# The last items of an eight-core GRU kernel: another order for the counts, the measures and the outputs

## The chip, the cores and the metric

The kernel runs on the 8 cores of one Trainium2 chip. Every core runs the same program; the four batch rows lie on the even cores, and the odd ones work on zeros. The time of an execution is that of its slowest core, in microseconds (us). The kernel before took 249.45 us as the median of three executions (248.80 to 249.81). The profiled execution, from which all rows come, took 248.82 us; the span of its slowest core, core 6, is 247.1 us, and the other 1.72 us lie around it.

## The reference

For each batch row `x` is 512 steps of 512 values. A first layer adds a residual and a normalised copy of `x`, and a GRU then runs over the result:

```
def cell(h, x):
    gi = x @ W_ih + b_ih
    gh = h @ W_hh + b_hh
    r = sigmoid(i_r + h_r);  z = sigmoid(i_z + h_z)
    n = tanh(i_n + r * h_n)
    h_new = (1.0 - z) * n + z * h
out = x1 + all h_new
```

The output is the first layer's result `x1` plus all states.

## The kernel before

The GRU is not run step by step. It is iterated: one sweep takes the states of the sweep before at all 512 steps, computes the gates for all of them as large matmuls, and then solves the linear recurrence `h = z*h + (1-z)*n` with a scan along time. There are 12 sweeps (one on the input, five coarse, one in the middle, four fine, one final).

A sweep has 8 items: 4 chunks of 128 state channels, times 2 segments of 256 steps. Items are numbered through all sweeps, 0 to 95; the final sweep is items 88 to 95. Its order is `ORDER`, so items 92 and 93 are chunks 2 and 3 of the first segment, and items 94 and 95 the same chunks of the second.

One item goes through the engines like this (lines of the kernel before):

- PE: the matmuls of the three gates into PSUM (L820).
- ACT: the sigmoid of the reset gate (L398), the two sigmoids of the update gate (L410, L411), and later the tanh (L429).
- DVE: the reset product (L605) and the tanh's argument (L611), which are the "sums" of an item; later the scan (L633).
- POOL: the addend `(1-z)*n` of the scan (L311).

In the final sweep a check is added to each item. It finds out whether the iteration has settled: POOL subtracts the old states from the new (`movement`, L333), ACT squares that (`squared`, L450), and DVE counts the values under a bound (`settled`, L650). ACT also measures how far the states are from those of the middle sweep (`far`, L440). At the end PE adds all counts (L847), and DVE makes a flag of them (L674, L676). Two buffers are used in turn: the difference of item i waits for the square of item i-2, and that square for the count of item i-2.

The output has four quarters of 128 steps. For each, PE transposes the states of the four chunks (L840), DVE adds `x1` (L656, `output`), and SP stores 256 KB (L282). Quarters 0 and 1 need the scan of item 93, quarters 2 and 3 that of item 95. Between the two groups of transposes PE runs dummy matmuls on a blank tile (`warm`, L686), whose number is the last entry of `WARM`. The transposes are fp32, 128x128 each.

After the flag, all engines meet at a barrier, each loads the flag (L852), and a branch jumps over the repeat, which is there for states that have not settled. SP then waits for the four stores.

What sets the order: each engine runs its instructions in the order in which they are issued. `steps` sorts all pairs of item and step by a slot, item number plus a lag that is written by hand for each step and kind of sweep. The lags of the final sweep are the third numbers of each group in these calls, on ACT and DVE:

```
for i, step in steps((1, 1.3, 1.2, 1.3), (1.6, 2.15, 1.75, 1.3), (2.2, 2.65, 1.95, 2.2), ...
for i, step in steps((0.3, 1, 1.6, 1), (0.75, 1.45, 1.3, 1.3), (2.35, 3.15, 2.95, 2.3), ...
    if i == last and step in (1, 2):
        output(step - 1)
```

On DVE the outputs are put in by hand: quarter 0 ahead of the sums of item 95, quarter 1 ahead of its scan, quarters 2 and 3 behind it.

Of the kernel before, what the change touches and what calls it, by code (L numbers as in the profile page):

```python
# [37 lines left out]
Z_BANKS = 5  # L38
WEIGHTS_LOW = 2.0 ** 11
FAR = 2.0 ** -12  # L40
WARM = (14, 2, 3, 9, 11, 7, 28)
SETTLED = 2.0 ** -17
GATE_R, GATE_Z, GATE_N, GATES = 0, 1, 2, 3
INPUT, COARSE, MID, FINE, FINAL = "input", "coarse", "mid", "fine", "final"
# [3 lines left out]
def cond_resid_gru(nc, x, h0, q, rms_w, wkT, woT, ln_g, ln_b, w_ih, w_hh, b_ih, b_hh, out):  # L48
    T, D = x.shape
    C = D // P  # L50
    N = T // P
    SEGS = 2
# [4 lines left out]
    TOTAL = ITEMS * len(SWEEPS)  # L57
    assert C == 4 and N == 4 and PER == 2 and T // SUM_BLOCKS * PER == P

    with ExitStack() as ctx:  # L60
# [126 lines left out]
        def kind(i):  # L187
            return SWEEPS[i // ITEMS]
# [49 lines left out]
        def steps(*lags):  # L238

            order = []
            for n, (coarse, mid, fine, whole) in enumerate(lags):
                slot = -1.0
                for i in range(TOTAL):

                    slot = max(i + {COARSE: coarse, MID: mid, INPUT: whole}.get(kind(i), fine), slot + 1e-4)
                    order.append((slot, i, n))
            return [(i, n) for _, i, n in sorted(order)]
# [17 lines left out]
        with nc.Block() as block:  # L267
# [73 lines left out]
            def _(act):  # L341
# [26 lines left out]
                def x1_out(n):  # L368
                    act.wait_ge(x1_turned, n + 1)
                    act.copy(x1T[:, :, n * P:n * P + P], turn_banks[n][:]  # L370
                             .rearrange("p (c t) -> p c t", c=C)).then_inc(x1T_ready, 1)
# [80 lines left out]
                def low_weights_scaled(h):  # L452

                    act.wait_ge(whh_diff_ready, h + 1)
                    act.activation(whh_low[:, h, :], whh_diff[h % 2][:, 0:GATE_N, :], ACT.Copy, scale=WEIGHTS_LOW)
                    act.activation(whh_low_n[h // 2][:, h % 2, :], whh_diff[h % 2][:, GATE_N, :], ACT.Copy,
                                   scale=WEIGHTS_LOW).then_inc(whh_low_ready, 1)

                for i, step in steps((1, 1.3, 1.2, 1.3), (1.6, 2.15, 1.75, 1.3), (2.2, 2.65, 1.95, 2.2),
                                    (2.4, 1.85, 5.3, 2.9), (4.2, 4.55, 4.3, 3.85), (0, -0.35, -0.2, 0)):  # L460
                    (reset_gate, update_gate, tanh, far, squared, seed)[step](i)
                    if step != 2:
                        continue
                    if 3 <= i < 3 + C:
                        low_weights_scaled(i - 3)
                    if i == 0:
                        for n in range(N // SEGS, N):
                            x1_out(n)
                    elif i <= C:

                        act.wait_ge(whh_in, 16 * C)
                        act.copy(whh16[:, i - 1, :], whh_sb[:, i - 1, :]).then_inc(whh16_ready, 1)

            @block.vector
            def _(dve):
# [138 lines left out]
                def low_weights_made(h):  # L614

                    dve.wait_ge(whh16_ready, h + 1)
                    dve.wait_ge(x1_ready, N)
                    if h >= 2:
                        dve.wait_ge(whh_low_ready, h - 1)
                    for g in range(GATES):  # L620
                        last = dve.tensor_tensor(whh_diff[h % 2][:, g, :], whh_sb[:, h, g * D:g * D + D],
                                                 whh16[:, h, g * D:g * D + D], ALU.subtract)
                    last.then_inc(whh_diff_ready, 1)
# [21 lines left out]
                def settled(i):  # L645

                    if kind(i) == FINAL:
                        m = i % ITEMS
                        dve.wait_ge(sq_ready, m + 1)
                        dve.tensor_scalar(still[:, m % 2, :], moved2[:, m % 2, :], SETTLED * SETTLED, None, ALU.is_le,  # L650
                                          ALU.add, accum_out=still_n[:, m:m + 1]).then_inc(still_ready, 1)

                def output(n):

                    dve.wait_ge(out_turned, n + 1)
                    dve.tensor_tensor(o_sb[:, n, :], x1[:, n, :], out_banks[n][:], ALU.add).then_inc(out_ready, 1)  # L656

                last = TOTAL - 1
                for i, step in steps((0.3, 1, 1.6, 1), (0.75, 1.45, 1.3, 1.3), (2.35, 3.15, 2.95, 2.3),
                                    (1.25, 1.85, 1.45, 1.8), (2.87, 3.18, 2.73, 4.35), (5, 5.35, 5, 4.4)):  # L660
                    if i == last and step in (1, 2):

                        output(step - 1)
                    (preactivations, reset_product, recurrence, argument, small_states, settled)[step](i)
                    if step == 2 and i < 2 + C:
                        if 2 <= i:
                            low_weights_made(i - 2)
                    if i == last and step == 2:
                        for n in range(N // SEGS, N):
                            output(n)  # L670
                dve.wait_ge(far_ready, ITEMS)
                dve.tensor_scalar(still_n[:, ITEMS:2 * ITEMS], far_n[:], FAR, None, ALU.is_le).then_inc(far_within, 1)
                dve.wait_ge(still_sum, 1)
# [6 lines left out]
            def _(pe):  # L680
                pe.wait_ge(warm_ready, 1)

                def warm(n, place=p_rn[0]):

                    for _ in range(n):
                        pe.matmul(place[:, 0:L], blank[:, 0:P], blank[:], start=True, stop=True)  # L686


                warm(WARM[0])
                pe.wait_ge(consts, 4)  # L690
# [15 lines left out]
                pe.matmul(y_banks[1][:], ident[:], x_sb[:, 1, :], start=True, stop=False)  # L706
                warm(WARM[1])
                pe.wait_ge(br_ready, 1)
# [21 lines left out]
                for n in range(2):  # L730
                    pe.matmul(y_banks[n][:], exp_rows[:], values[:], start=False, stop=True).then_inc(proj_done, 1)
                    warm(WARM[2 + n], p_z[0])
                pe.wait_ge(key_sq, 1)
                pe.wait_ge(key_dot, 1)
                pe.matmul(p_x[1][:], exp_rows[:], values[:], start=True, stop=True).then_inc(proj_done, 1)
                warm(WARM[4])

                def turn_x1(n):
                    pe.wait_ge(x1_ready, n + 1)
                    if n == 2:  # L740
                        pe.wait_ge(x1T_ready, n - 1)
                    for c in range(C):
                        last = pe.transpose(turn_banks[n][:, c * P:c * P + P], x1[:, n, c * P:c * P + P], ident[:])
                    last.then_inc(x1_turned, 1)
# [80 lines left out]
                for n in range(N // SEGS):  # L825
                    turn_x1(n)
                    warm(WARM[5])
                for i in range(TOTAL):
# [5 lines left out]
                for n in range(N):  # L834
                    if n == N // SEGS:
                        warm(WARM[6], p_rn[0])
                    if n % 2 == 0:
# [15 lines left out]
        with nc.If(unsettled != 0):  # L853
# [4 lines left out]
            step, step_sq, step_still = x1T[:, 0, :], x1T[:, 1, :], x1T[:, 2, :]  # L858
# [134 lines left out]
```

## Time and profile before

| what | before |
|---|---|
| median of three executions | 249.45 us (248.80 to 249.81) |
| profiled execution | 248.82 us |
| its span, slowest core | 247.1 us (others 243.3 to 246.6) |
| PE busy | 237.4 us (96%) |
| DVE busy | 187.0 us (76%) |
| ACT busy | 171.6 us (69%) |
| POOL busy | 117.4 us (48%) |
| last matmul of a sweep ends | about 237 us |

The table's busy times are means over the whole span. PE fills it up to 237 us, where the matmuls of item 95 end. The last 10 us are another stage: there PE has only transposes and dummies, and the work goes from engine to engine. What is asked of the profile in that stage is which wait ends last.

### The profile page before, as it was taken

The numbers are of one execution on the slowest core, as the hardware profiler recorded it, in microseconds if no ns is written. First come the engines' busy times: TensorE is split into PE (matmuls) and PEld (weight loads), VectorE is DVE, ScalarE is ACT, GpSimd is POOL, SyncE is SP. The second block draws the span as 40 slices with busy tenths as digits, with TensorE's granted clock in tenths as the row PEclk, the third lists the DMA queues.
The fourth block names the chain that finished last, engine by engine and source line by source line (L and its number), as shares of the span: only waits on it lengthen the run. The fifth ranks groups of instructions, "written<-read, shape, count | busy, mean of one in ns | idle before, by whom it ended". The sixth has DMA issues, their size and how long they took to land.

```text
span 247.1 us, 5243 instructions; the slowest of 8 cores (243.3 to 247.1 us)
## 1 busy us (share of the span) xinstructions
PE 237.4 (96%) x1744; PEld 188.5 (76%) x1744; DVE 187.0 (76%) x412; ACT 171.6 (69%) x503; POOL 117.4 (48%) x170
## 2 busy tenths in 40 slices
PE   8899999999999999999999999987999999999992
PEld 3222388888888888888888888866888888888781
DVE  1144665336676999999999989877888888888885
ACT  2016042464886887777777768896888888898982
POOL 1000000231232444444444429998767777677971
PEclk9998589999999999999999999999999999999998
DMA  6999920000000000000000000000000000000013
GB/s 134 304 348 338 323 92 0 0 3 0 1 0 0 3 0 4 1 4 0 3 0 3 1 1 3 0 3 0 1 4 0 3 1 4 0 3 0 0 48 127
DMA packets 3087, 10.87 MB, mean 44 GB/s; under 512 B 738, under 2 KB 738, under 8 KB 2804
## 3 DMA queue, kind: packets, MB, share of 16 engines
q1 hardware_dynamic: 2592, 10.49, 13.1%
q8 instruction: 14, 0.23, 0.4%
q10 hardware_dynamic: 468, 0.05, 0.2%
q14 instruction: 13, 0.11, 0.1%
HBM read 9.49 MB, written 1.05 MB: 43 GB/s over the span
## 4 chain that ended last, share of the span: by engine, by line
PE 72%; DVE 13%; ACT 5%; issue 4%; DMA 3%; POOL 3%; SPq 1%; ACTq 0%; POOLq 0%; DVEq 0%
PE p_rn L820 24%; PE p_z L820 11%; PE p_rn L790 11%; PE p_z L790 6%; DMA x_sb<-x 3%; PE p_rn L811 3%; PE p_rn L809 3%; DVE p_rn L602 2%; DVE p_rn L611 2%; DVE h L633 2%; PE p_rn L686 2%; PE p_rn L802 2%; PE p_z L802 1%; PE p_z L711 1%; ACT y L394 1%
## 5 line engine op out<-in xcount | busy, mean ns | idle before, releaser
L311 POOL TENSOR_TENSOR add<-wo_sb,x_sb 128x256 f32<-128x256 f32 x96 | 69.8, 727 | 69.7 <-ACT x_sb L429 51.8
L820 PE MATMUL p_rn<-d,whh 128*128 128x256 f16 x320 | 56.0, 273 | 2.8 <-POOL d L321 2.8
L820 PE MATMUL p_rn<-h,whh 128*128 128x256 f16 x320 | 54.8, 273 | 0.0
L429 ACT ACTIVATE x_sb<-p_rn 128x256 f32<-128x256 f32 x96 | 36.7, 382 | 12.3 <-DVE p_rn L599 4.4
L820 PE MATMUL p_z<-d,whh 128*128 128x256 f16 x160 | 43.6, 272 | 0.0
L820 PE MATMUL p_z<-h,whh 128*128 128x256 f16 x160 | 43.6, 272 | 0.0
L398 ACT ACTIVATE wk_sb<-p_rn 128x256 f32<-128x256 f32 x80 | 30.7, 384 | 14.8 <-PE p_rn L820 14.3
L611 DVE TENSOR_TENSOR p_rn<-p_rn,gi 128x256 f32<-128x256 f32 x88 | 38.0, 431 | 2.8
L820 PEld LDWEIGHTS p_rn<-d,whh 128*128 128x128 f16 x320 | 29.6, 98 | 11.4 <-POOL d L321 8.1
L633 DVE TENSOR_TENSOR_SCAN h<-p_z,h,add 128x256 f16<-128x256 f32 x48 | 35.8, 745 | 0.1
L820 PEld LDWEIGHTS p_rn<-h,whh 128*128 128x128 f16 x320 | 31.0, 98 | 4.2 <-DVE h L633 0.3
L411 ACT ACTIVATE p_z<-p_z 128x256 f32<-128x256 f32 x80 | 32.0, 400 | 0.0
L633 DVE TENSOR_TENSOR_SCAN h_cur<-p_z,h_cur,add 128x256 f32<-128x256 f32 x40 | 29.7, 741 | 2.0 <-POOL add L311 2.0
L410 ACT ACTIVATE wo_sb<-p_z 128x256 f32<-128x256 f32 x80 | 30.9, 386 | 0.0
L295 POOL CAST gi_sb<-gi 128x512 f16<-128x512 f32 x8 | 4.9, 609 | 53.5 <-DVE gi L578 53.5
L790 PE MATMUL p_rn<-x1T,wih_sb 128*128 128x256 f32 x128 | 29.0, 380 | 0.0
L321 POOL TENSOR_TENSOR d<-h_cur,h 128x256 f16<-128x256 f32 x40 | 26.9, 673 | 0.6 <-DVE h_cur L633 0.4
L790 PEld LDWEIGHTS p_rn<-x1T,wih_sb 128*128 128x128 f32 x128 | 24.2, 190 | 3.4 <-issue 0.2
L605 DVE TENSOR_TENSOR p_rn<-p_rn,wk_sb 128x256 f32<-128x256 f32 x40 | 17.2, 431 | 9.7 <-ACT wk_sb L398 9.3
L602 DVE SCALAR_TENSOR_TENSOR p_rn<-p_rn,bhh_sb,wk_sb 128x256 f32<-128x256 f32 x48 | 22.6, 471 | 2.5 <-ACT y L394 2.2
L811 PE MATMUL p_rn<-wih_sb,ident 128*128 128x256 f16 x80 | 19.6, 273 | 0.0
L809 PE MATMUL p_rn<-wih_sb,ident 128*128 128x256 f16 x80 | 19.6, 272 | 0.0
(155 smaller groups left out, 392.5 us busy)
## 6 DMA issues: line engine op xcount, KB each, us to landing
wih_sb<-w_ih SPq DMA_DIRECT2D x4, 768.0 KB, 16.1
whh_sb<-w_hh SPq DMA_DIRECT2D x4, 768.0 KB, 22.6
x_sb<-x SPq DMA_DIRECT2D x4, 256.0 KB, 4.7
wk_sb<-wkT SPq DMA_DIRECT2D x1, 1024.0 KB, 9.6
wo_sb<-woT SPq DMA_DIRECT2D x1, 1024.0 KB, 12.4
out<-xb SPq DMA_DIRECT2D x4, 256.0 KB, 2.1
norm_rows<-ln_b ACTq DMA_DIRECT2D x1, 2.0 KB
norm_rows<-ln_g ACTq DMA_DIRECT2D x1, 2.0 KB
```

The costliest lines, as they stand in the source:

```text
L311: pool.tensor_tensor(add[:, i % SLOTS, :], zc[:, i % SLOTS, :], nt[:, i % SLOTS, :], ALU.mult).then_inc(add_ready, 1)
L398: act.activation(rs[:, i % SLOTS, :], products_r(i), ACT.Sigmoid).then_inc(r_ready, 1)
L410: act.activation(zc[:, i % SLOTS, :], pre, ACT.Sigmoid, scale=-1.0)
L411: act.activation(update(i), pre, ACT.Sigmoid).then_inc(z_ready, 1)
L429: act.activation(nt[:, i % SLOTS, :], products_n(i), ACT.Tanh).then_inc(n_ready, 1)
L602: dve.scalar_tensor_tensor(out=products_n(i), in0=products_n(i), scalar=b_n, in1=r, op0=ALU.add, op1=ALU.mult).then_inc(rhn_ready, 1)
L611: dve.tensor_tensor(products_n(i), products_n(i), gi[:, chunk(i), GATE_N, seg(i)], ALU.add).then_inc(npre_ready, 1)
L633: dve.tensor_tensor_scan(states[:, chunk(i), s.start + 1:s.stop + 1], update(i), add[:, i % SLOTS, :], states[:, chunk(i), s.start:s.start ...
L790: last = pe.matmul(places[g], wih_sb[:, h, columns(g)], x1T[:, h, s], start=(h == 0 and g != GATE_N), stop=(h == C - 1), skip_group_check= ...
L809: pe.matmul(places[g], ident16[:], base_high[:, c, KEPT[g], s], start=(g != GATE_N), stop=False, skip_group_check=True)
L811: pe.matmul(places[g], ident16[:], base_low[:, c, KEPT[g], s], start=False, stop=False, skip_group_check=True)
L820: last = pe.matmul(places[g], whh16[:, h, columns(g)], states_of(i, h)[:, h, s], start=False, stop=(n == C - 1), skip_group_check=True)
```

## The change

The change touches three places, all at the end of the final sweep.

```
-WARM = (14, 2, 3, 9, 11, 7, 28)
+WARM = (14, 2, 3, 9, 11, 7, 18)
...
+                    if i >= TOTAL - 3 and step in (3, 4):
+                        continue
                     (reset_gate, update_gate, tanh, far, squared, seed)[step](i)
...
+                for i in range(TOTAL - 3, TOTAL):
+                    far(i)
+                    squared(i)
...
-                    if i == last and step in (1, 2):
-
-                        output(step - 1)
+                    if i == last and step == 2:
+                        output(0)
+                    if i > last - 3 and step == 5:
+                        continue
                     (preactivations, reset_product, recurrence, argument, small_states, settled)[step](i)
...
                     if i == last and step == 2:
-                        for n in range(N // SEGS, N):
-                            output(n)
+                        output(1)
+                        settled(last - 2)
+                        settled(last - 1)
+                        output(2)
+                        output(3)
+                        settled(last)
```

There are 18 dummy matmuls in place of 28. The instructions on ACT, DVE and POOL stay the same in number and shape; POOL's order is not touched. Lines below the first insertion shift by 3 to 10.

DVE, from the count of item 91 to the end. `xb` is the output tile, `p_z1`, `p_z2`, `p_rn0` and `p_rn1` the transposed quarters 0 to 3; `x1T` holds squares and counts; `p_rn2` is the bank of item 95. Before:

```order
L650 TENSOR_SCALAR x1T,still_n<-x1T 128x256 [waits sq_ready]
L656 TENSOR_TENSOR xb<-x1,p_z1 128x512 [waits out_turned]
L605 TENSOR_TENSOR p_rn2<-p_rn2,wk_sb 128x256 [waits r_ready]
L611 TENSOR_TENSOR p_rn2<-p_rn2,gi 128x256 [waits rhn_ready]
L633 SCALAR_TENSOR_TENSOR h_fin<-p_z4,h_fin,add 128x256 [waits h_ready,add_ready]
L650 TENSOR_SCALAR x1T,still_n<-x1T 128x256 [waits sq_ready]
L656 TENSOR_TENSOR xb<-x1,p_z2 128x512 [waits out_turned]
L633 SCALAR_TENSOR_TENSOR h_fin<-p_z0,h_fin,add 128x256 [waits h_ready,add_ready]
L656 TENSOR_TENSOR xb<-x1,p_rn0 128x512 [waits out_turned]
L656 TENSOR_TENSOR xb<-x1,p_rn1 128x512 [waits out_turned]
L650 TENSOR_SCALAR x1T,still_n<-x1T 128x256 [waits sq_ready] x3
```

The same place on DVE in the changed kernel:

```order
L655 TENSOR_SCALAR x1T,still_n<-x1T 128x256 [waits sq_ready]
L610 TENSOR_TENSOR p_rn2<-p_rn2,wk_sb 128x256 [waits r_ready]
L616 TENSOR_TENSOR p_rn2<-p_rn2,gi 128x256 [waits rhn_ready]
L638 SCALAR_TENSOR_TENSOR h_fin<-p_z4,h_fin,add 128x256 [waits h_ready,add_ready]
L655 TENSOR_SCALAR x1T,still_n<-x1T 128x256 [waits sq_ready]
L661 TENSOR_TENSOR xb<-x1,p_z1 128x512 [waits out_turned]
L638 SCALAR_TENSOR_TENSOR h_fin<-p_z0,h_fin,add 128x256 [waits h_ready,add_ready]
L661 TENSOR_TENSOR xb<-x1,p_z2 128x512 [waits out_turned]
L655 TENSOR_SCALAR x1T,still_n<-x1T 128x256 [waits sq_ready] x2
L661 TENSOR_TENSOR xb<-x1,p_rn0 128x512 [waits out_turned]
L661 TENSOR_TENSOR xb<-x1,p_rn1 128x512 [waits out_turned]
L655 TENSOR_SCALAR x1T,still_n<-x1T 128x256 [waits sq_ready]
```

The two sums of item 95 now stand ahead of quarter 0, quarter 0 stands behind the scan of item 94, quarter 1 behind the scan of item 95, and two of the three last counts stand ahead of quarters 2 and 3.

ACT, from the last tanh to the end; `far_sq` is the measure, `x1T` the square. Before:

```order
L429 ACTIVATE x_sb<-p_rn2 128x256 [waits add_ready,npre_ready]
L440 ACTIVATE far_sq,far_n<-d16_1 128x256 [waits far_ready]
L450 ACTIVATE x1T<-x1T 128x256 [waits still_ready,moved_ready]
L440 ACTIVATE far_sq,far_n<-d16_1 128x256 [waits far_ready]
L450 ACTIVATE x1T<-x1T 128x256 [waits still_ready,moved_ready]
L440 ACTIVATE far_sq,far_n<-d16_1 128x256 [waits far_ready]
L450 ACTIVATE x1T<-x1T 128x256 [waits still_ready,moved_ready]
L440 ACTIVATE far_sq,far_n<-d16_1 128x256 [waits far_ready]
```

The same place on ACT in the changed kernel:

```order
L429 ACTIVATE x_sb<-p_rn2 128x256 [waits add_ready,npre_ready]
L440 ACTIVATE far_sq,far_n<-d16_1 128x256 [waits far_ready] x2
L450 ACTIVATE x1T<-x1T 128x256 [waits still_ready,moved_ready]
L440 ACTIVATE far_sq,far_n<-d16_1 128x256 [waits far_ready]
L450 ACTIVATE x1T<-x1T 128x256 [waits still_ready,moved_ready]
L440 ACTIVATE far_sq,far_n<-d16_1 128x256 [waits far_ready]
L450 ACTIVATE x1T<-x1T 128x256 [waits still_ready,moved_ready]
```

All of these stood behind the last tanh already. The measure of each of the last three items now stands ahead of its square, and the last instruction of ACT is the square of item 95.

## Rows read from the trace of the kernel before

**Rows 1.** Chain that ended last, core 6: start us, us, what.

```profile
244.07 0.42 ACT x1T L450
```

**Rows 2.** Timeline, DVE: start us, us, instruction, [idle before <- releaser].

```profile
237.05 0.39 DVE L650 TENSOR_SCALAR_CACHE_REDUCE x1T<-x1T 128x256 f32<-128x256 f32 x1
...
237.88 0.69 DVE L656 TENSOR_TENSOR xb<-x,p_z 128x512 f32<-128x512 f32 x1 [0.43 <-PE p_z L840]
238.49 0.42 DVE L605 TENSOR_TENSOR p_rn<-p_rn,wk_sb 128x256 f32<-128x256 f32 x1
238.95 0.43 DVE L611 TENSOR_TENSOR p_rn<-p_rn,gi 128x256 f32<-128x256 f32 x1
239.29 0.74 DVE L633 TENSOR_TENSOR_SCAN h_fin<-p_z,h_fin,add 128x256 f32<-128x256 f32 x1
239.95 0.39 DVE L650 TENSOR_SCALAR_CACHE_REDUCE x1T<-x1T 128x256 f32<-128x256 f32 x1
...
240.26 0.68 DVE L656 TENSOR_TENSOR xb<-x,p_z 128x512 f32<-128x512 f32 x1
240.86 0.74 DVE L633 TENSOR_TENSOR_SCAN h_fin<-p_z,h_fin,add 128x256 f32<-128x256 f32 x1
242.36 1.28 DVE L656 TENSOR_TENSOR xb<-x,p_rn 128x512 f32<-128x512 f32 x2 [0.75 <-PE p_rn L840]
243.56 0.41 DVE L650 TENSOR_SCALAR_CACHE_REDUCE x1T<-x1T 128x256 f32<-128x256 f32 x1
...
243.90 0.41 DVE L650 TENSOR_SCALAR_CACHE_REDUCE x1T<-x1T 128x256 f32<-128x256 f32 x1
...
244.52 0.42 DVE L650 TENSOR_SCALAR_CACHE_REDUCE x1T<-x1T 128x256 f32<-128x256 f32 x1 [0.20 <-ACT x1T L450]
...
245.69 0.14 DVE L676 TENSOR_SCALAR flag<-still_all 1x1 int32<-1x1 f32 x1
```

**Rows 3.** Timeline, ACT, from the last reset gate.

```profile
236.94 0.43 ACT L398 ACTIVATE wk_sb<-p_rn 128x256 f32<-128x256 f32 x1
...
238.17 0.45 ACT L411 ACTIVATE p_z<-p_z 128x256 f32<-128x256 f32 x1
239.41 0.38 ACT L429 ACTIVATE x_sb<-p_rn 128x256 f32<-128x256 f32 x1 [0.79 <-DVE p_rn L611]
239.69 0.41 ACT L440 ACTIVATE far_sq<-d 128x256 f32<-128x256 f16 x1
...
240.09 0.41 ACT L450 ACTIVATE x1T<-x1T 128x256 f32<-128x256 f32 x1
```

**Rows 4.** Timeline, POOL, the last two addends and differences.

```profile
237.18 0.73 POOL L311 TENSOR_TENSOR add<-wo_sb,x_sb 128x256 f32<-128x256 f32 x1 [0.41 <-ACT x_sb L429]
...
239.88 0.73 POOL L311 TENSOR_TENSOR add<-wo_sb,x_sb 128x256 f32<-128x256 f32 x1 [1.28 <-ACT x_sb L429]
240.56 0.74 POOL L333 TENSOR_TENSOR x1T<-h_fin,h_cur 128x256 f32<-128x256 f32 x1
241.69 0.73 POOL L333 TENSOR_TENSOR x1T<-h_fin,h_cur 128x256 f32<-128x256 f32 x1 [0.39 <-DVE h_fin L633]
```

**Rows 5.** Timeline, PE, after the last matmul of the sweep.

```profile
237.19 1.09 PE L840 MATMUL p_z<-ident,h_fin 128*128 128x128 f32 x8 [0.29 <-DVE h_fin L633]
238.12 3.22 PE L686 MATMUL p_rn<-blank 128*128 128x256 f16 x28
241.66 1.09 PE L840 MATMUL p_rn<-ident,h_fin 128*128 128x128 f32 x8 [0.33 <-DVE h_fin L633]
```

**Rows 6.** A stretch: PE, PEld, DVE, ACT, POOL busy, granted clock, DMA share, GB/s.

```profile
241.60:242.70 1.10, 1.03 (x8) 0.86 (x8) 0.35 (x2) 0.55 (x3) 0.73 (x1) 1.00 0.64 238
```

**Rows 7.** Instructions of line 957: durations ns, first and last start us.

```profile
L957 SPq EVENT_SEMAPHORE  x1: 17/17/17, 247.1 to 247.1; - x1
```

**Rows 8.** Timeline, SP: the last store is issued.

```profile
243.67 0.33 SPq L282 DMA_DIRECT2D out<-xb  x1
```

**Rows 9.** Line 282: the four stores from issue to landing.

```profile
DMA to landing us min/median/max: 2.0/2.1/2.1
```

## The prediction

> **What bounds the kernel now.** I read three views: the chain of waits for what ends the span, then the timelines of the engines in the last 10 us for who waits for whom, then the instructions of the last line for the margin that the stores have. The chain ends over the check, not over the output: the square of item 95 on ACT is a link in it [rows 1], and behind it come the last count and the flag on DVE. So a shift of the last count shifts the end of the span.
>
> Three things are to be seen in DVE's timeline [rows 2]. It waits 0.43 us for the transposes of quarter 0, up to 237.88. The two sums of item 95 stand behind that wait and behind the output, and start at 238.49. After the last scan (240.86) it waits 0.75 us for the transposes of quarters 2 and 3, and only behind those two outputs come three counts; the last of them waits a further 0.20 us for ACT.
>
> The sums could have been earlier: the reset gate of item 95 is done at 236.94 + 0.43 = 237.37, and ACT then idles 0.79 us before the last tanh, waiting for the sum [rows 3].
>
> **The change part by part.** All times are those of core 6. A pace is the distance of two starts in the rows.
>
> *The sums ahead of quarter 0.* DVE's count that starts at 237.05 gives way 0.31 us later (239.95 to 240.26 is that pace), so DVE is free at 237.36, and the reset gate is there at 237.37. With 0.02 us to start, the first sum begins at 237.39 in place of 238.49: 1.10 earlier. The second comes 0.46 later, at 237.85, and ends at 238.28. The scan of item 94 follows 0.34 later, at 238.19; its addend ends at 237.18 + 0.73 = 237.91 on POOL [rows 4], so it doesn't wait.
>
> *The last tanh.* It needs the sum (238.28) and ACT. ACT's second sigmoid starts at 238.17, and its pace is 0.28 (tanh to measure, 239.41 to 239.69) [rows 3], so the tanh starts at 238.45, not at 239.41: 0.96 earlier, and no longer the full 1.10, as ACT is now the later one. It takes 0.38 to 0.45 us (the two durations of ACT in these rows); with the longer one it ends at 238.90. POOL's addend starts 0.09 behind it, as before (239.79 to 239.88), at 238.99, and ends at 239.72. POOL is free by then: its difference of item 93 started right behind the addend at 237.18.
>
> *Quarter 0 and the last scan.* The scan of item 94 at 238.19, the count of item 92 at 238.85 (pace 0.66), quarter 0 at 239.16 (0.31), and DVE is free at 239.76 (0.60, from 240.26 to 240.86). The addend is there at 239.72, so the last scan starts at 239.76 in place of 240.86: 1.10 earlier. Quarter 0 moves from 237.88 to 239.16; nothing waits for its store but the end.
>
> *Quarter 1 and the two counts.* Before, quarter 1 stood ahead of the last scan and DVE idled 0.75 us behind it. Now quarter 1 (0.60) and two counts (0.34 and 0.31) lie in that place. The scan gives way at 240.42, quarter 1 at 241.02, the first count at 241.36, the second at 241.67. Quarter 2 starts at 241.67 and quarter 3 at 242.27, which ends at 242.95. The last count starts at 242.87; before it started at 244.52. That is 1.65 us earlier: 1.10 from the scan, and 0.55 for the rest.
>
> Each wait that now stands in this row is covered:
> - the transposes start 0.06 behind the scan's end (241.60 to 241.66), so at 240.56, and the first four are read 0.70 later (241.66 to 242.36), at 241.26; DVE comes at 241.67. All eight end 1.09 behind their start [rows 5], at 241.65; quarter 3 comes at 242.27.
> - the square of item 93: behind the tanh come two measures, 0.28 + 0.40 + 0.40 after 238.45, so it starts at 239.53 and ends by 239.95; its count is at 241.02.
> - the square of item 94 needs POOL's difference, which starts 0.68 behind the addend (239.88 to 240.56) and takes 0.74, so it ends at 240.41; the square ends at about 240.86, and its count is at 241.36. This margin, 0.50 us, is the smallest in front of the outputs.
> - the square of item 95 needs the count of item 93: 0.51 behind that count's start as before (243.56 to 244.07) is 241.53, and it ends at 241.95. POOL's last difference (scan's end at 240.50, then 0.09 and 0.73) is done at 241.32. The last count comes at 242.87, so the 0.20 us wait and the idle 1.9 us of ACT are gone.
>
> *The measures behind the tanh.* The same instructions in the same stretch; each square of items 93 and 94 comes one measure (0.40) later than it would. I cost this at nothing, as the margins above hold with it. Without that cover it would cost the 0.40.
>
> *Ten dummies fewer.* 28 took 3.22 us, 0.115 each [rows 5]; 18 end at about 240.2, ahead of the transposes at 240.56. With 28 they would end at 241.34 and the first four transposes at about 242.0, 0.35 behind DVE's 241.67. So the cut saves nothing against the kernel before, but the new order needs it. What it may cost is the clock: the last eight transposes ran at a granted clock of 1.00, which is 2.4 GHz [rows 6], 0.3 us behind dummies, and the new gap is as long. At half the clock they take at most twice 1.09 us, end at 242.74, and hold quarter 3 back by 0.47. I take nothing, the row's own level, and keep 0.47 for the range.
>
> *Does the flag or a store end the span?* SP reaches its wait for the stores at 247.1 [rows 7]. The last store is issued 0.03 behind quarter 3's end, at 243.67 [rows 8], and lands 2.1 us later [rows 9], at 245.8: 1.3 us to spare. Quarter 3 gains only 243.64 - 242.95 = 0.69. So the store lands at 245.1, and SP comes at 247.1 - 1.65 = 245.45. The flag still ends the span, with 0.35 to spare.
>
> *DVE's counts beside POOL.* POOL's addend at 239.88 lay wholly beside a count of DVE (239.95, 0.39 us) and took 0.73, as long as the one at 237.18, beside most of which no count ran [rows 2, 4]. So I add nothing where the new addend (238.99) starts beside the count of item 92 (238.85); the other bound is that it stands still for what is left of that count, 238.85 + 0.39 - 238.99 = 0.25. The Trainium skill (Perfetto Trace Analysis, Optimizing Scalar/DVE Operations) speaks for that bound: POOL and DVE share a read port of SBUF, it says, and a DVE operation in a two-port mode locks it. By the rule the gain would be 0.25 smaller, by the row it is not.
>
> **Sum.** 248.82 - 1.65 = 247.17 for an execution like the profiled one, which was at the low end of the three runs (248.80 to 249.81). Against their median: 249.45 - 1.65 = 247.80, or 0.66% less.
>
> **The rivals.** About 0.5% (1.25 us) is what a measurement of this kernel can tell from no change.
>
> - *The stores end the span.* For it: quarters 2 and 3 gain only 0.69, as two counts went ahead of them, and the margin shrinks from 1.3 to 0.35. Against: it would need a landing 0.35 us later than the 2.1 seen, and the four lie between 2.0 and 2.1. If the stores bound in full, the gain is 0.69: 248.76.
> - *Part of the gain is lost.* The clock falls ahead of the transposes (0.47), or the last scan is late by a tanh or an addend that takes longer. For it: four engines now follow each other within 0.05 us at the last scan. The gain is then 0.9 to 1.4, and the time about 248.3.
> - *POOL's addend stands still beside the count of item 92.* 0.25 us, all of it on the path: the gain is 1.40, the time 248.05. Against it are the two addends of equal length. The Trainium skill's shared port, named above, would make it so.
> - *The counts hold the outputs: slower.* The place is the count of item 94, behind which quarters 2 and 3 and the last count now queue on DVE. It decides against the change when the square of item 94 ends later than 241.36 + 1.65 = 243.0. For it: the chain tanh, addend, difference, square runs over three engines and two buffers, and before, ACT sat 1.9 us in that loop. If both counts had to wait for a full round, 0.73 (POOL) + 0.41 (ACT) + 0.41 (DVE) each, it is 3.1 us: 249.45 - 1.65 + 3.1 = 250.9. Against: by the rows the square is there 0.5 us early, and DVE has 1.2 us of other work between the scan and the counts.
>
> **How the numbers follow.** The forecast gets 0.72, the stores 0.08, the lost part 0.12, the still addend 0.03, the held outputs 0.05. With a gain of 1.65 and medians that move by some 0.4 (the spread of the three runs), the forecast lies beyond 1.25 about five times in six: 0.60 faster, 0.12 within. The stores lie within. Of the lost part and the still addend a third is faster (0.05), the rest within. Of the held outputs 0.03 is slower. That makes 0.65 faster, 0.32 within and 0.03 slower. The range goes from 247.0 (the forecast and the spread of the runs below it) to 248.8, which takes in the lost part and the stores.
>
> **What would show it.** In the profile after: the sums of item 95 start 0.02 behind the last reset gate; the last tanh starts one pace behind the second sigmoid; DVE has no idle time over 0.1 us from there to the last count; the last scan is about 1.1 and the last count about 1.65 earlier, measured from the count of item 91; SP's last wait is no longer than before. I am wrong if DVE waits for a square or for PE in front of quarter 2, or if SP ends behind the last landing.

## The result, and the profile after

| what | before | after |
|---|---|---|
| median of six executions, same chip | 249.26 us | 247.17 us (246.60 to 247.51) |
| ratio after to before | | 0.9906 (0.9881 to 0.9931) |
| profiled execution | 248.82 us | 246.73 us |
| its span, slowest core | 247.1 us (core 6) | 245.1 us (core 2) |
| count of item 91 to the end of the span | 10.04 to 10.06 us on all cores | 8.44 or 8.45 us on six cores, 8.35 on two |

By the ratio the kernel became 0.94% faster; the two medians differ by 2.09 us, which is 0.84%. One of the six executions of before, 253.07 us, fell in a slower state, and the ratio, like all comparisons of times below, leaves out executions in that state. Forecast were 0.66% and 1.65 us: the right side, but too small, as the ratio forecast (0.9934) lies just above the interval. The last line of the table is the one to compare first. It measures the changed stage alone, from the same event in both kernels, and it gives 1.61 us. So the stage moved nearly as the sum said, and some 0.5 us came from elsewhere.

The page of the changed kernel begins with the span and the busy time of each engine, and has the granted clock in 40 slices:

```profile
span 245.1 us, 5223 instructions; the slowest of 8 cores (240.9 to 245.1 us)
PE 236.2 (96%) x1734; PEld 187.5 (77%) x1734; DVE 186.7 (76%) x412; ACT 171.5 (70%) x503; POOL 117.4 (48%) x170
PEclk9979679999999999999999999999999999999999
```

Against the table of before, the busy times changed by at most 1.2 us (PE, ten dummies fewer), although the kernel is 2 us faster. The gain is in waits, and busy shares don't show it. The clock row has another thing to keep in mind: the 7, the 6 and the 7 in the first six slices, on this core, between 12 and 37 us into the span.

The chain of waits of core 2 (start us, us, what), from the scan of item 94 to the flag:

```profile
237.81 0.74 DVE h_fin L638
238.55 0.32 DVE x1T L655 x2
238.87 0.60 DVE xb L661
239.47 0.66 DVE h_fin L638
240.13 0.58 DVE xb L661
240.71 0.68 DVE x1T L655 x4
241.39 1.20 DVE xb L661 x2
242.59 0.34 DVE x1T L655 x2
242.92 0.09 DVE still_n L682
...
243.59 0.14 DVE flag L686
```

Each piece down to the ninth starts where the one before it ends. DVE no longer waits for anybody between the scan of item 94 and the counts' sum; ACT's square of item 95, a link of the chain before [rows 1], is gone from it. From 237.81 to the ninth piece this stretch is bound by the length of DVE's own work.

DVE's timeline has the same in starts, to be held against [rows 2]:

```profile
236.65 0.39 DVE L655 TENSOR_SCALAR_CACHE_REDUCE x1T<-x1T 128x256 f32<-128x256 f32 x1
...
237.00 0.43 DVE L610 TENSOR_TENSOR p_rn<-p_rn,wk_sb 128x256 f32<-128x256 f32 x1
...
238.47 0.39 DVE L655 TENSOR_SCALAR_CACHE_REDUCE x1T<-x1T 128x256 f32<-128x256 f32 x1
...
239.39 0.74 DVE L638 TENSOR_TENSOR_SCAN h_fin<-p_z,h_fin,add 128x256 f32<-128x256 f32 x1
240.05 0.66 DVE L661 TENSOR_TENSOR xb<-x,p_z 128x512 f32<-128x512 f32 x1
...
241.30 1.28 DVE L661 TENSOR_TENSOR xb<-x,p_rn 128x512 f32<-128x512 f32 x2
242.50 0.41 DVE L655 TENSOR_SCALAR_CACHE_REDUCE x1T<-x1T 128x256 f32<-128x256 f32 x1
```

None of these lines carries a bracket with an idle time; before there were three, 0.43, 0.75 and 0.20 us. The other engines in the same stretch, the tanh and the last square on ACT, the last addend and difference on POOL, dummies and transposes on PE:

```profile
237.72 2.13 PE L696 MATMUL p_rn<-blank 128*128 128x256 f16 x18
...
238.07 0.45 ACT L429 ACTIVATE x_sb<-p_rn 128x256 f32<-128x256 f32 x1
...
238.60 0.73 POOL L311 TENSOR_TENSOR add<-wo_sb,x_sb 128x256 f32<-128x256 f32 x1 [0.40 <-ACT x_sb L429]
...
240.19 1.09 PE L850 MATMUL p_rn<-ident,h_fin 128*128 128x128 f32 x8 [0.34 <-DVE h_fin L638]
240.21 0.73 POOL L333 TENSOR_TENSOR x1T<-h_fin,h_cur 128x256 f32<-128x256 f32 x1 [0.20 <-DVE h_fin L638]
...
241.14 0.42 ACT L450 ACTIVATE x1T<-x1T 128x256 f32<-128x256 f32 x1 [0.28 <-DVE x1T L655]
```

The waits that are left are here: PE waits 0.34 us for the scan, as long as before (0.33 [rows 5]), POOL 0.20 in place of 0.39 [rows 4], and ACT 0.28 where it idled 1.9 us. None of it holds DVE any longer. Measured from the count of item 91 (237.05 before, 236.65 after), the steps are:

| step | before | forecast | after |
|---|---|---|---|
| first sum of item 95 | +1.44 | +0.34 | +0.35 |
| last tanh | +2.36 | +1.40 | +1.42 |
| last addend | +2.83 | +1.94 | +1.95 |
| last scan | +3.81 | +2.71 | +2.74 |
| quarter 2 | +5.31 | +4.62 | +4.65 |
| last count | +7.47 | +5.82 | +5.85 |

At the end of the span stand SP's load of the flag and its last wait (durations ns, first and last start us), and the landings of the four stores:

```profile
L862 SPq TENSOR_LOAD <-flag x1: 462/462/462, 244.0 to 244.0; - x1
...
L967 PEldq COMPARE_BRANCH  x1: 353/353/353, 244.7 to 244.7; - x1
...
L967 SPq EVENT_SEMAPHORE  x1: 17/17/17, 245.0 to 245.0; - x1
```

```profile
DMA to landing us min/median/max: 2.0/2.1/2.3
```

SP's last wait takes the same 17 ns as before [rows 7], so the flag and the branch still end the span, not the stores. The store issued at 242.61 lands at 244.71, and SP comes to that wait at 244.99. But within the branch the end has passed from SP to PE, as PE's last instruction of that line shows on core 6 before and on core 0 after:

```profile
L957 PEldq COMPARE_BRANCH  x1: 344/344/344, 246.7 to 246.7; - x1
...
L967 PEldq COMPARE_BRANCH  x1: 450/450/450, 243.9 to 243.9; - x1
```

Before, SP's wait was the last instruction on seven cores of eight. After, SP is through 8.35 us behind the count of item 91, and on six cores PE's branch ends 0.09 us later: it takes 450 ns in place of 344 (cores 0, 4, 5 and 7) or begins 0.09 later (cores 2 and 6). The two cores at 8.35 are those on which it does neither.

### The profile page after: what moved, and what is told of

It reads as the page before. It is cut to its first block, busy times and chain, and to the rows that moved or that the text cites. A ratio compares the mean times of both kernels' runs of the same rounds, so it can differ in the third digit from the quotient of the medians.

```text
span 245.1 us, 5223 instructions; the slowest of 8 cores (240.9 to 245.1 us)
## 1 busy us (share of the span) xinstructions
PE 236.2 (96%) x1734; PEld 187.5 (77%) x1734; DVE 186.7 (76%) x412; ACT 171.5 (70%) x503; POOL 117.4 (48%) x170
## 4 chain that ended last, share of the span: by engine, by line
PE 70%; DVE 13%; ACT 5%; DMA 4%; issue 4%; POOL 3%; SPq 1%; ACTq 0%; POOLq 0%; DVEq 0%
PE p_rn L830 24%; PE p_z L830 11%; PE p_rn L800 11%; PE p_z L800 6%; DMA wk_sb<-wkT 4%; PE p_rn L821 3%; PE p_rn L819 3%; DVE p_rn L607 2%; DVE p_rn L616 2%; PE p_z L721 2%; DVE h L638 2%; PE p_rn L696 2%; PE p_z L812 2%; PE p_rn L812 2%; ACT y L394 1%
```

## What is to be explained, and the theories

Of the 2.09 us between the two profiled executions, the changed stage has 1.61. From the first scan (line 638, 633 before) to the count of item 91 both take 189.6 us. The rest lies ahead of the first scan (0.39) and around the span (0.08). The change has no instruction there. What the first 47 us look like in one execution of the changed kernel, on two of its cores, is told by the span and mean granted clock of each core, by the scans (first and last start) and by the windows (us, then busy us of PE, PEld, DVE, ACT and POOL, granted clock, DMA share, GB/s):

```profile
core 1: 240.9 us, clock 1.000
core 2: 245.1 us, clock 0.979
```

```profile
L638 DVE TENSOR_TENSOR_SCAN h<-p_z,h,add x48: 733/746/755, 42.9 to 139.2; 128x256 f16<-128x256 f32 x48
...
L638 DVE TENSOR_TENSOR_SCAN h<-p_z,h,add x48: 734/744/755, 47.1 to 143.3; 128x256 f16<-128x256 f32 x48
```

```profile
25.00:30.00 5.00, 5.00 (x38) 3.58 (x38) 4.37 (x9) 0.88 (x2) 0.00 (x0) 1.00 1.01 350
...
20.00:25.00 5.00, 4.90 (x16) 1.47 (x14) 2.44 (x18) 2.82 (x6) 0.00 (x0) 1.00 0.99 349
25.00:30.00 5.00, 5.00 (x18) 2.06 (x18) 3.67 (x9) 1.02 (x2) 0.00 (x0) 0.68 1.05 345
30.00:35.00 5.00, 5.00 (x31) 4.01 (x29) 3.21 (x7) 1.12 (x3) 0.00 (x0) 0.64 0.50 182
```

In the scans and in the windows core 1 stands first: its first scan is at 42.9 us, and of its windows one is shown. The other scan and the last three windows are core 2's. With the same program, core 2 reaches its first scan 4.2 us later. It ran at the full level (1.00, 2.4 GHz) and with PE 4.90 of 5.00 us busy from 20 to 25 us, and then spent part of the next 10 at the half level (1.2 GHz); from 25 to 30 us it ran 18 matmuls, core 1 in the same 5 us 38. Core 1 stayed at 1.00 throughout the head. In the profiled executions a core spends none, 6.8 or 10.2 us of this head at 1.2 GHz (one core of a_third 17.1). In the changed kernel the mean span of the 10.2 kind is 4.6 us longer than that of the first (table under a_third). Since the slowest of eight cores gives the time, what these draws come to is part of every median.

Two theories of these 0.5 us follow, which the expectations call A and B. A: the change is worth the 1.6 us of the stage, and the rest is the head, drawn anew each time. B: the change is worth 2 us or more, and a repetition shows it. Beside them, each term of the forecast's sum has its own rival.

## The experiments

**a_again and b_again: both kernels unaltered, in one series.** No edit.

> The changed kernel once more, unaltered. The new order shortens the stretch from the count of item 91 to the end of the span from 10.05 to 8.44 us, on every core of the two profiles; that is 1.61 us, 0.65% of 249.3. The first measurement gave a ratio of 0.9906, 2.3 us. Theory A (the rest is the head: how long each core runs at the lower clock before the first scan differs from execution to execution, and the change does not touch it): the ratio comes back towards 0.9935, between 0.992 and 0.996, and the stretch is 8.44 again. Theory B (the change also shortens something ahead of the last items or around the span): the ratio stays at 0.991 or lower, with the stretch at 8.44.

> The kernel before once more, unaltered, as the measure of chance: both theories expect 1.000; its own scatter (interval) tells how much of the 0.4 to 0.7 us beyond 1.61 a repeat of the same program can make. Theory A: the ratio misses 1 by up to 0.002, and the times of the first scan differ between cores by 3 to 4 us and from one execution to the next. Theory B: the ratio stays within 0.001.

a_again took 247.01 us (median of six), a ratio of 0.9923 (0.9903 to 0.9943), with a stretch of 8.44 to 8.45 us from the count of item 91 to the end, 8.36 on one core. b_again took 249.23 us (median of 12), a ratio of 0.9996 (0.9976 to 1.0015), with 10.04 to 10.06. The stretch repeats to 0.02 us, but for the one core, in executions whose spans differ by 3 us between cores. The ratio came nearer to the forecast's 0.9934, which is now inside the interval. That is for A, but does not exclude B. b_again's ratio lies within what either theory allowed it.

**a_28_dummies: the changed order with the old number of dummies.**

```
-WARM = (14, 2, 3, 9, 11, 7, 18)
+WARM = (14, 2, 3, 9, 11, 7, 28)
```

> The changed kernel with 28 dummies in place of 18. Forecast's theory (the dummies then end behind the last scan and hold the transposes): from the count of item 91, the transposes start at 4.30 us in place of 3.54, quarter 2 on DVE at 5.00 in place of 4.65, and the stretch to the end of the span is 8.79 in place of 8.44. Rival (the dummies only keep the clock, and the transposes have room): 8.44.

246.87 us in one execution; the stretch is 8.46 to 8.48 us, not the 8.79 that the forecast's 0.35 stands for. PE's timeline on core 5, where the count of item 91 starts at 236.40:

```profile
237.47 3.22 PE L696 MATMUL p_rn<-blank 128*128 128x256 f16 x28
...
240.52 1.04 PE L850 MATMUL p_rn<-ident,h_fin 128*128 128x128 f32 x8
...
241.16 1.28 DVE L661 TENSOR_TENSOR xb<-x,p_rn 128x512 f32<-128x512 f32 x2
```

The transposes start 3.05 us behind the first dummy, not 3.22: one dummy gives way after 0.109 us, and the 3.22 of the row [rows 5] has the last one's drain in it, with which the next matmul overlaps. So they start at +4.12, not at the forecast's +4.30 or so, and quarter 2 is 0.11 late. At the end of the span 0.03 is left of that, and the rows of the last line tell where the rest went. SP ends 0.11 later than in the changed kernel (8.46 to 8.48 against 8.35), but here PE's branch took 344 to 350 ns on all cores and ended ahead of SP, while in the changed kernel PE's branch comes 0.09 behind SP on six cores. Ten dummies fewer are worth 0.11 us on DVE's path, and PE's branch takes most of it back. This term of the forecast was three times too large.

**sums_alone: the old order, with only quarter 0 moved behind the sums of item 95.**

```
-                    if i == last and step in (1, 2):
-                        output(step - 1)
+                    if i == last and step == 2:
+                        output(1)
...
+                    if i == last and step == 3:
+                        output(0)
```

> The kernel before with one part of the change: quarter 0 behind the two sums of item 95, still ahead of the scan of item 94; quarter 1, the counts, the measures and 28 dummies as before. Forecast's theory: sums 1.10 earlier, the last scan 0.49 earlier (quarter 0 and the count lie in front of it), but the 28 dummies end 4.29 us behind the count of item 91, so the transposes start 0.31 earlier and the stretch is 9.74 in place of 10.05. Rival (the sums are the whole gain): 8.9 or less.

248.42 us in one execution; the stretch is 9.55 to 9.58 us, so 0.49 of the 1.61 comes with the sums, where I expected 0.31. The 28 dummies were expected to hold the transposes until +4.29; these started at +4.13 (241.29, from a count of item 91 at 237.16). The rival, by which the sums are all of it (8.9 or less), falls. DVE and PE on core 0 (DVE with its last scan, quarters 2 and 3; then PE):

```profile
240.50 0.74 DVE L633 TENSOR_TENSOR_SCAN h_fin<-p_z,h_fin,add 128x256 f32<-128x256 f32 x1
...
241.29 1.09 PE L841 MATMUL p_rn<-ident,h_fin 128*128 128x128 f32 x8
...
241.98 1.29 DVE L656 TENSOR_TENSOR xb<-x,p_rn 128x512 f32<-128x512 f32 x2 [0.75 <-PE p_rn L841]
```

The scan is 0.47 earlier than before (+3.34 against +3.81), and DVE waits for the transposes as long as it did before, 0.75 us [rows 2]. The sums let the scan come forward; the wait behind it is only filled by what the rest of the change puts there.

**counts_last: the changed order, but the counts of items 93 and 94 behind quarters 2 and 3.**

```
                         output(1)
-                        settled(last - 2)
-                        settled(last - 1)
                         output(2)
                         output(3)
+                        settled(last - 2)
+                        settled(last - 1)
                         settled(last)
```

> The changed kernel with one part undone: the counts of items 93 and 94 stand behind quarters 2 and 3 again. Measured from the count of item 91. Forecast's theory (the counts fill a wait, and the flag ends the span): quarter 2 starts at 4.24 in place of 4.65, but the square of item 95 waits for a count again, the last count starts at 6.40 in place of 5.85, and the stretch to the end of the span is 8.99 in place of 8.44. Rival (the stores end the span, the counts only hold the outputs back): quarters 2 and 3 come 0.41 earlier and the stretch is 8.03.

247.97 us in one execution; the stretch is 8.99 to 9.00 us (one core 8.90), as expected. The place of the two counts is worth 0.55 us. DVE's and ACT's lines on core 2:

```profile
241.66 1.29 DVE L661 TENSOR_TENSOR xb<-x,p_rn 128x512 f32<-128x512 f32 x2 [0.17 <-PE p_rn L850]
...
243.38 0.42 ACT L450 ACTIVATE x1T<-x1T 128x256 f32<-128x256 f32 x1 [1.74 <-DVE x1T L655]
243.82 0.42 DVE L655 TENSOR_SCALAR_CACHE_REDUCE x1T<-x1T 128x256 f32<-128x256 f32 x1 [0.20 <-ACT x1T L450]
```

Both old waits are back: DVE's for the transposes (0.17), and at the end the loop from count to square to count, where ACT idles 1.74 us and DVE 0.20. The stores' rival (8.03 here) falls: the outputs come 0.43 us earlier than in the changed kernel, and the span ends later.

**measures_mixed: the changed order, with ACT's measures and squares in the order of before.**

```
-                    if i >= TOTAL - 3 and step in (3, 4):
-                        continue
...
-                for i in range(TOTAL - 3, TOTAL):
-                    far(i)
-                    squared(i)
```

> The changed kernel with ACT in the order of before: each square one measure earlier, the rest unaltered. Forecast's theory (squares have room): the squares of items 93 and 94 come up to 0.40 earlier, the stretch from the count of item 91 to the end of the span stays 8.44. Rival (the order on ACT is part of the gain, as the measures would come between the tanh and the squares): over 8.5.

The stretch is 8.44 to 8.46 us, that of the changed kernel: ACT's order is worth nothing here. (The square of item 93 does come 0.40 earlier, as expected.) The execution took 248.38 us, 1.2 more than the changed kernel's median, with the same stage. Its slowest core reached the first scan at 48.64 us, in place of 47.07. This single run shows how far a time can move with the same stage.

**dummies_18: the old order with 18 dummies.**

```
-WARM = (14, 2, 3, 9, 11, 7, 28)
+WARM = (14, 2, 3, 9, 11, 7, 18)
```

> The kernel before with 18 dummies in place of 28, nothing else. PE then idles about 1.4 us in front of the last eight transposes in place of 0.33. Forecast's theory (dummies cost and save nothing here): the transposes take 1.09 us at the full clock and the stretch is 10.05. Rival (the granted clock has fallen by then): the transposes take up to 2.18 us, quarter 2 starts later, and the stretch is 10.2 to 10.9.

248.88 us in one execution (a second took 249.16); the last count at +7.47 to +7.48 as before, the stretch 10.04 to 10.14. On the five cores with over 10.1 the last instruction is PE's branch, as in the changed kernel; on the other three SP's wait. PE on core 6:

```profile
241.73 1.09 PE L840 MATMUL p_rn<-ident,h_fin 128*128 128x128 f32 x8 [1.42 <-DVE h_fin L633]
```

The transposes take 1.09 us behind an idle time of 1.42 us, as behind 0.33 [rows 5], and the granted clock from 241.70 to 242.85 is 1.00. The 0.47 us that the forecast held in its range for a fallen clock isn't there, at four times the gap that the change leaves.

**act_quarter: a further step. PE adds `x1` to quarter 1 in PSUM, and ACT copies it out behind its last square; DVE has one output fewer. Dummies 3 in place of 18, since PE has `x1` times `ident` to do as well.**

```
-WARM = (14, 2, 3, 9, 11, 7, 18)
+WARM = (14, 2, 3, 9, 11, 7, 3)
...
+                act.wait_ge(out_turned, 2)
+                act.copy(o_sb[:, 1, :], out_banks[1][:]).then_inc(out_copied, 1)
...
-                        output(1)
...
+                    if n == 1:
+                        pe.matmul(out_banks[n][:], ident[:], x1[:, n, :], start=True, stop=False, ...)
```

Quarter 1's transposes add to that bank, as matmuls against `ident`, and SP stores the quarters in the order 0, 2, 1, 3.

> A step further than the change: quarter 1 leaves DVE. PE adds x1 to it in PSUM by a matmul with the identity, in the place of 15 of the 18 dummies, and ACT copies it out behind its last square. Forecast's theory (DVE, which has no idle time left behind the last scan, sets the end): the last count starts at 5.44 in place of 5.85 behind the count of item 91, held now by the transposes, and the stretch is 8.03 in place of 8.44; the ratio to the kernel before is lower by 0.0016 than that of the changed kernel, 0.990 to 0.991. Rival (ACT or the store of quarter 1 takes the place of DVE): 8.3 or more.

247.20 us (median of the six executions compared), ratio 0.9913 (0.9897 to 0.9928), where 0.990 to 0.991 was expected. The last count is at +5.43, 0.42 earlier, as expected; but the stretch is 8.37 to 8.49 us, not 8.03. SP's load of the flag, and its waits at the last line, on core 2:

```profile
L869 SPq TENSOR_LOAD <-flag x1: 737/737/737, 243.6 to 243.6; - x1
```

```profile
SPq L974 <- DMA out<-xb: 0.3, 1, 0.3
```

```profile
DMA to landing us min/median/max: 2.0/2.4/2.6
```

Three stores are issued between 241.65 and 242.51 us. The four land after up to 2.6 us instead of 2.3, the load of the flag beside them takes 737 ns instead of 462, and SP then waits 0.3 us for a store. What the flag gained, the stores took. Here the forecast's rival of the stores comes true: DVE's last count is 0.42 earlier than in the changed kernel, but the last store is issued only 0.15 earlier (+5.81 against +5.96) and lands later.

**a_third: the changed kernel once more, to tell A from B.** No edit.

> The changed kernel a third time, to tell how far one comparison may lie from the next. Theory A (the end of the span is 1.61 us shorter, on every core alike, and the rest of a difference is which core and which head is drawn): the stretch from the count of item 91 to the end of the span is 8.35 to 8.45 us on all cores; the ratio lies between 0.990 and 0.996. The two ratios so far, 0.9906 and 0.9923, have 0.9935 at the upper edge or inside; pooled with this one the class of cores with the longest stretch at the lower clock is 1.6 to 1.7 us shorter than before. Theory B (0.4 us or more comes from elsewhere): the ratio is 0.992 or lower again, and that class is 2.0 us or more shorter.

The ratio is 0.9915 (0.9883 to 0.9947), the stretch 8.43 to 8.45 us on all cores. The ratio suits A (0.990 to 0.996) and B (0.992 or lower) alike, so the comparison of medians decides nothing. The spans of single cores do. I pooled the executions that the comparisons use, 48 of before and 17 of after, and compared cores with like heads, told apart by their mean granted clock (± is one standard error, each core or execution taken as a draw of its own):

| | before | after | difference |
|---|---|---|---|
| mean over all cores' spans | 245.49 | 243.87 | 1.62 |
| cores with the longest stretch at 1.2 GHz | 246.70 | 244.93 | 1.77 ± 0.06 |
| cores with the middle one | 245.13 | 243.56 | 1.57 ± 0.09 |
| cores with none | 242.02 | 240.33 | 1.69 ± 0.17 |
| mean time (slowest core) | 249.13 | 247.10 | 2.03 ± 0.12 |

The mean core gained 1.62 us, as the stage did, and no class gained the 2.0 or more of B. The class that the expectation names gained 1.77, a little over A's 1.6 to 1.7. B falls for the stage and for the core; the remainder belongs to the slowest of eight. Its span lies 1.86 us above that of the mean core before and 1.53 after, which is 0.33 of the missing 0.41; the other 0.08 lies around the span (1.78 before, 1.70 after).

**quarter_early: act_quarter with quarter 1's copy ahead of ACT's last two squares, stored in the order 0, 1, 2, 3.**

```
-                for i in range(TOTAL - 3, TOTAL):
-                    far(i)
+                far(TOTAL - 3)
+                squared(TOTAL - 3)
+                act.wait_ge(out_turned, 2)
+                act.copy(o_sb[:, 1, :], out_banks[1][:]).then_inc(out_copied, 1)
+                for i in range(TOTAL - 2, TOTAL):
                     squared(i)
+                    far(i)
```

> The version with quarter 1 on ACT, but with its copy ahead of the last two squares, and stored ahead of quarters 2 and 3, the last two measures behind their squares. In the version before this one the last count came 0.42 earlier, but three stores were issued within 0.9 us at the end, SP's load of the flag took 0.74 in place of 0.46 us and SP waited 0.3 us for a store, so the stretch was 8.37 to 8.49. Theory of the stores (they took the place of DVE as what ends last): with quarter 1 stored about 1.3 us ahead of quarter 2, the load of the flag takes 0.46 again and the stretch is 8.0 to 8.1, the ratio about 0.0016 lower than that of the changed kernel beside it. Rival (the shorter way to the flag is held by something else, the barrier or the branch): 8.3 or more.

247.39 us (median of the five executions compared, 247.22 to 247.97), ratio 0.9927 (0.9899 to 0.9956), not 0.0016 below the changed kernel's 0.9915 of the same series but 0.0012 above it, within both intervals. The stretch is 8.02 to 8.03 us (7.94 on one core), the shortest of all. ACT's copy, DVE's last outputs and last count on core 1, the load of the flag on SP, and the landings:

```profile
241.08 0.65 ACT L479 COPY xb<-p_z 128x512 f32<-128x512 f32 x1
...
242.52 1.28 DVE L666 TENSOR_TENSOR xb<-x,p_rn 128x512 f32<-128x512 f32 x2
243.72 0.41 DVE L660 TENSOR_SCALAR_CACHE_REDUCE x1T<-x1T 128x256 f32<-128x256 f32 x1
```

```profile
L871 SPq TENSOR_LOAD <-flag x1: 462/462/462, 245.2 to 245.2; - x1
```

```profile
DMA to landing us min/median/max: 2.1/2.1/2.1
```

The last count is at +5.43 as in act_quarter. With one store out earlier, the landings are 2.1 us again and the load 462 ns, so what act_quarter lost, it lost with the crowding of its stores. The stage is 0.42 us shorter than in the changed kernel. Its time can't be told from the changed kernel's: in the profiled execution the slowest core reached its first scan at 48.69 us, against 47.07.

## Why the prediction was wrong, and where it was right

**The step that failed is the last one of the sum**, "Against their median: 249.45 - 1.65 = 247.80". It carries a difference found at the end of one core's span over to medians of the slowest of eight cores, as if all ahead of the stage and around the span stood still: it put that part at nothing. Measured, it is 0.42 us, a quarter of the gain forecast. Time less stretch is mean 239.08 us in the executions of before and 238.66 in those of after, and that is the gap between 1.61 and 2.03. In the other kernels, whose instructions up to the first scan are the same, it goes from 238.40 (a_28_dummies, one execution) to 239.94 (measures_mixed, one). The fairest of them to compare is quarter_early, where the mean of five executions is 239.46, 0.80 above that of the changed kernel. So kernels can differ there by more than after does from before, with no instruction changed there. The forecast knew the scatter of the three runs and put it into the range, at 0.4 us, but didn't name where it comes from: that the head is drawn per core was to be seen in the spans of the eight cores (243.3 to 247.1 us before).

Whether all of the 0.42 is chance stays open. It is shown that the stage is shorter by 1.6 to 1.7 us on every core of the profiled executions and the mean core by 1.62, and that the first 47 us scatter by several us between cores. That the changed program draws other heads than the old one was not tested by itself, and 17 executions against 48 don't exclude it.

**The path on DVE** came out as summed: the six steps of the table above are 0.01 to 0.03 us behind their forecasts, and the last count moved by 1.62 in place of 1.65. That the end of the span followed it by 1.61 is in part luck. The forecast took the way from the last count to the end as unaltered, and its length is the same, 2.58 us before and 2.59 after. But SP got through it in 2.50, 0.08 less than before, and PE's branch put 0.09 on top. Of the stage's 1.61 us, 0.49 come with the sums (10.05 to 9.56, sums_alone) and the last 0.55 with the place of the counts (9.00 to 8.44, counts_last); ACT's order brings nothing. Between sums_alone and counts_last, 9.56 and 9.00, lies chiefly quarter 1 behind the scan. The scan starts at +2.74 in the changed kernel in place of +3.34; that quarter 1 alone does this is argued from the order, as that edit was not run alone.

**Ten dummies fewer**: mis-sized. "0.115 each" divided 3.22 us, which holds the last one's drain, by 28; the pace is 0.109, and PE starts the transposes with no gap. 0.35 us was forecast as the price of 28, and 0.11 at the last count and 0.03 at the end were measured. The total didn't suffer, as the forecast had this term as the price of not making the cut. What the forecast didn't see is the other side of the cut: in the four profiles with 28 dummies PE's branch ended the span on 1 core of 32, in the six with 18 on 41 of 48. No run shows why PE's branch is later there.

**The clock at the transposes**: the row's level was the right one, and dummies_18 shows it at 1.42 us of idle time. In the changed kernel too the transposes took 1.09 us, and nothing of the 0.47 held in the range was lost.

**The measures behind the tanh**: cost nothing, as said. **The addend beside the count**: it lay from 238.60 to 239.33, beside the last 0.26 us of DVE's count (238.47 to 238.86) and then beside quarter 0, and took 0.73 us, as long as the two of [rows 4], of which the one at 239.88 had a count beside it for 0.39 us, not for its whole length. The Trainium skill's rule of the shared port (Perfetto Trace Analysis, Optimizing Scalar/DVE Operations) is about DVE operations in a two-port mode; if this count were one, the addend would have stood still for up to 0.25 us, and the trace shows no such standstill. **The counts hold the outputs**: no; the count that was to wait, item 94's, started at 240.97, behind a square that ended at 240.47.

**The flag ends the span, with 0.35 us to spare**: right on the way that the flag takes, with 0.28 us measured between the last landing and SP's wait (244.71 and 244.99). It takes more than a shorter way of DVE to make a store the last: in quarter_early the last count was as early as in act_quarter, and only act_quarter, with three stores within 0.9 us, ended on one.

## What to carry to other kernels

Where DVE's chain ends the span, list what it waits for and put work that is ready into the wait; each of the three moves is summed from paces (start to start), and such a sum held here to 0.03 us at DVE's last count. Take the pace of a pipelined row without the drain of its last instruction. Compare a stage from event to event on every core before comparing medians: with eight cores whose heads differ by over 4 us, a gain of half a microsecond can't be read from six executions, and it is plain in the stretch.

## What the runs showed of the hardware that was not expected

- The same program's head takes 42.9 us on one core and 47.1 on another in one execution; the second core spent 10.2 us of it at 1.2 GHz, the first none. The stage gained 1.6 us, less than half of that difference.
- A load of the flag took 462 ns with the last stores issued at their usual distance, and 737 ns in act_quarter, where three stores were issued within 0.9 us; the longest landing rose from 2.3 to 2.6 us with it, and in quarter_early, with the stores apart, the load took 462 ns again.
- PE's last branch took 344 ns on some cores of the changed kernel and 450 on others, and on cores 2 and 6 it took 353 but began 0.09 us later. Where it did neither, the stretch was 8.35 instead of 8.44 us.
- Transposes ran at the full level (granted clock 1.00) behind 1.42 us without a matmul in dummies_18, where the prediction had held half the clock possible behind 0.3.
